# Two rings for the low parts of GpSimd and VectorE, and a batch tile's gathers moved half a chunk forward

## What was changed

GpSimd's low parts get a ring of four slots of their own (`zlow_pool`), VectorE's keep `zlow`, now of two slots, and `low_free` is the number of low passes that must have been done when the same engine's slot comes round. The pieces of a gather start at `layer` 0 of the third chunk (before, at `layer` 1) and end at `layer` 0 of the second chunk of the next tile (before, at `layer` 1); the pieces that the first tile issues keep their places.

```diff
+POOL_LOW_RING = 4
+VECTOR_LOW_RING = 2
...
-GATHER = (0, 5, 11, 16, 22, 27, 34, F)
-GATHERED_AHEAD = 3
+GATHER = (0, 6, 11, 17, 22, 28, 33, F)
+GATHER_AHEAD = 16
+GATHER_SECOND = (GATHER_AHEAD, 22, 28, 34, F)
...
-        zlow = sb("zlow", [128, SPLIT_RING, 2, N], FP32R)
+        zlow_pool = sb("zlow_pool", [128, POOL_LOW_RING, 2, N], FP32R)
+        zlow = sb("zlow", [128, VECTOR_LOW_RING, 2, N], FP32R)
...
-                    self.low_free = self.split - SPLIT_RING
...
+                    same, ring = (pool, POOL_LOW_RING) if self.kind == "P" else (vector, VECTOR_LOW_RING)
+                    self.low_slot = same % ring
+                    self.low_free = 0
+                    if same >= ring:
+                        of = places(self.kind)
+                        position = places("PV").index(of[(same - ring) % len(of)])
+                        self.low_free = len(SPLIT) * ((same - ring) // len(of) + lap) + position + 1
...
             def low_part(grp):
                 pool.wait_ge(high_ready, grp.split)
                 wait_past(pool, low_done, grp.low_free)
-                pool.tensor_tensor(zlow[:, grp.slot, :, :], zfull[:, grp.pool_slot, :, :],
+                pool.tensor_tensor(zlow_pool[:, grp.low_slot, :, :], zfull[:, grp.pool_slot, :, :],
...
             def gather_part(bt, q, layer):
-                part = (2 * (q - 2) + layer - 1) if q >= 2 else GATHERED_AHEAD + 2 * q + layer
-                if part >= 0:
-                    tile = bt + 2 if q >= 2 else bt + 1
-                    if tile_after_next(bt) if q >= 2 else more(bt):
-                        gather(tile, GATHER[part], GATHER[part + 1])
+                part = 2 * ((q + 2) % CPB) + layer
+                if q < 2 and first_tile(bt):
+                    gather(1, GATHER_SECOND[2 * q + layer], GATHER_SECOND[2 * q + layer + 1])
+                elif q < 2 and part < len(GATHER) - 1 and more(bt):
+                    gather(bt + 1, GATHER[part], GATHER[part + 1])
+                elif q >= 2 and tile_after_next(bt):
+                    gather(bt + 2, GATHER[part], GATHER[part + 1])
...
-            gather(1, 0, GATHER[GATHERED_AHEAD])
+            gather(1, 0, GATHER_AHEAD)
...
             def low_part(grp):
                 dve.wait_ge(high_ready, grp.split)
                 wait_past(dve, low_done, grp.low_free)
-                dve.tensor_tensor(zlow[:, grp.slot, :, :], zp[:, :, :],
+                dve.tensor_tensor(zlow[:, grp.low_slot, :, :], zp[:, :, :],
...
+                low = zlow_pool if grp.kind == "P" else zlow
                 for i in range(2):
-                    ins = pe.matmul(bank, whigh[:, k, i, :], zlow[:, grp.slot, i, :], start=False,
+                    ins = pe.matmul(bank, whigh[:, k, i, :], low[:, grp.low_slot, i, :], start=False,
```

More of the change, by code:

```diff
@@ L271, in __init__ @@
                             self.vector_before = n
-        for of_, ring_ in (("W", WHOLE_RING), ("PV", SPLIT_RING), ("P", POOL_RING)):
+        for of_, ring_ in (("W", WHOLE_RING), ("PV", SPLIT_RING), ("P", POOL_RING), ("P", POOL_LOW_RING), ("V", VECTOR_LOW_RING)):
             assert CPB * len(places(of_)) % ring_ == 0
```

## The computation

```python
e = jnp.stack([tbl_0[ids[:, 0]], ..., tbl_38[ids[:, 38]]], axis=1)      # (1024, 39, 16)
h = x = e
for i, (W, b) in enumerate(zip(Ws, bs)):                                # L = 128, three layers
    Wr = W.reshape(F0, Fk, L)
    z = jnp.einsum('bfd,bgd->bfgd', x, h)
    cur = relu(jnp.einsum('bfgd,fgl->bld', z, Wr) + b[None, :, None])
    if i != n - 1:
        h, direct = cur[:, :L // 2], cur[:, L // 2:]
    else:
        direct = cur
    outs.append(direct)
z = concatenate(outs, axis=1).sum(-1)                                   # (1024, 256)
h = relu(concatenate([z, dense_ctx], axis=1) @ W_top1 + b_top1)
y = relu(h @ W_top2 + b_top2) @ W_top3
```

## Baseline

| | |
|---|---|
| time, median of 3 runs | 1362.77 us (1362.3 to 1364.1) |
| the profiled execution's own time | 1366.7 us |
| its span | 1364.9 us |
| mean granted TensorE clock | 0.975 |
| busy: TensorE / VectorE / GpSimd / ScalarE | 1228.6 / 1161.6 / 981.9 / 712.2 us |
| chain that ended last, by engine | PE 45%, DVE 22%, issue 14%, ACT 8%, DMA 5%, POOL 5% |

### Profiler output for the unedited kernel

One profiled execution on the slowest core, in us unless ns is written; L12 is line 12 of the kernel. 1 busy time (PEld: TensorE's weight loads), 2 busy tenths in 40 slices (PEclk: granted clock), 3 DMA queues, 4 the chain that ended last, 5 costly groups with the idle time before them and its releaser, 6 DMA issues.

```text
span 1364.9 us, 15882 instructions
## 1 busy us (share of the span) xinstructions
PE 1228.6 (90%) x4412; PEld 799.4 (59%) x4412; DVE 1161.6 (85%) x1097; ACT 712.2 (52%) x877; POOL 981.9 (72%) x649
## 2 busy tenths in 40 slices
PE   0389799998998989998999989999899998999997
PEld 0245566665665656665666666666566665666665
DVE  2189799997998779999799979999799997999995
ACT  0245655554555455555555565555455646555553
POOL 7678768884886848986689776888488875564663
PEclk9989899998999989999999989999899998999998
DMA  6265666553666435666455556655366663555640
GB/s 162 55 220 197 214 220 205 177 188 106 216 222 222 150 106 191 218 221 223 136 189 181 179 201 220 201 177 180 109 220 221 223 220 108 185 192 178 220 154 1
DMA packets 116267, 245.97 MB, mean 180 GB/s; under 512 B 11314, under 2 KB 23587, under 8 KB 112260
## 3 DMA queue, kind: packets, MB, share of 16 engines
q1 hardware_dynamic: 99364, 238.40, 50.1%
q0 software_dynamic: 9984, 2.58, 2.6%
q10 hardware_dynamic: 6880, 4.53, 1.3%
HBM read 232.68 MB, written 12.78 MB: 180 GB/s over the span
## 4 chain that ended last, share of the span: by engine, by line
PE 45%; DVE 22%; issue 14%; ACT 8%; DMA 5%; POOL 5%; DVEq 1%; ACTq 1%; POOLq 0%; SPq 0%
PE acc L811 15%; PE acc L805 10%; PE acc L821 9%; DVE zfull L690 9%; PE acc L793 7%; ACT zhigh L543 4%; DVE zlow L702 4%; POOL emb L417 4%; DMA emb<-in_tbl,idx 4%; DVE zp L694 4%; ACT h L552 2%; DVE zlast L708 2%; DVE zp L687 2%; POOL zlow L440 1%; DVE ztile L685 1%
## 5 line engine op out<-in xcount | busy, mean ns | idle before, releaser
L440 POOL TENSOR_TENSOR zlow<-zfull,zhigh 128x1024 fp32r<-128x1024 f32 x256 | 609.9, 2397 | 265.1 <-ACT zhigh L543 234.4
L811 PE MATMUL acc<-zhigh,whigh 128*128 128x512 f32 x896 | 399.9, 446 | 65.5 <-ACT zhigh L543 64.4
L417 POOL DMA_INDIRECT emb<-in_tbl,idx x312 | 296.7, 951 | 101.3 <-issue 80.5
L811 PE MATMUL acc<-zhigh,wlow 128*128 128x512 f32 x896 | 362.8, 405 | 0.0
L821 PE MATMUL acc<-zlow,whigh 128*128 128x512 f32 x896 | 321.4, 452 | 5.0 <-POOL zlow L440 5.0
L543 ACT ACTIVATE zhigh<-zp 128x1024 fp32r<-128x1024 f32 x192 | 196.6, 1024 | 213.9 <-DVE zp L694 165.9
L690 DVE TENSOR_TENSOR zfull<-xb,h 128x1024 f32<-128x1024 f32 x256 | 305.9, 1215 | 2.0
L543 ACT ACTIVATE zhigh<-zfull 128x1024 fp32r<-128x1024 f32 x256 | 270.8, 1058 | 62.1 <-DVE zfull L690 48.3
L702 DVE TENSOR_TENSOR zlow<-zp,zhigh 128x1024 fp32r<-128x1024 f32 x192 | 234.2, 1220 | 78.3 <-PE acc L821 54.0
L811 PEld LDWEIGHTS acc<-zhigh,whigh 128*128 128x128 f32 x896 | 175.2, 196 | 159.7 <-ACT zhigh L543 117.5
L694 DVE TENSOR_TENSOR zp<-xb,h 128x1024 f32<-128x1024 f32 x192 | 235.9, 1229 | 12.0
(11 more groups left out here) (84 smaller groups left out, 641.5 us busy)
## 6 DMA issues: line engine op xcount, KB each, us to landing
xb<-x_dram SPq DMA_DIRECT2D x128, 1024.0 KB, 6.5
z<-x_dram SPq DMA_DIRECT2D x31, 1792.0 KB, 9.5
xb<-x_dram SPq DMA_DIRECT2D x32, 768.0 KB, 4.4
x_dram<-xdup SPq DMA_DIRECT2D x32, 390.0 KB
xb<-x_dram SPq DMA_DIRECT2D x64, 128.0 KB, 4.5
emb<-in_tbl,idx POOLq DMA_INDIRECT x312, 4.6
xb<-in_w ACTq DMA_DIRECT2D x14, 128.0 KB
wt_sb<-in_wt ACTq DMA_DIRECT2D x2, 512.0 KB
```

The costliest lines, as they stand in the source:

```text
L417: pool.indirect_dma_start(out=emb[:, f * D:(f + 1) * D], out_offset=None, in_=tables[f], in_offset=bass.IndirectOffsetOnAxis(ap=idx[:, f:f ...
L440: pool.tensor_tensor(zlow[:, grp.slot, :, :], zfull[:, grp.pool_slot, :, :], zhigh[:, grp.slot, :, :].bitcast(FP32), ALU.subtract).then_in ...
L811: ins = pe.matmul(bank, part[:, k, i, :], zhigh[:, grp.slot, i, :], start=False, stop=False)
```

## A guess before measuring

TensorE and VectorE were taken as nearly full in ordinary chunks, with one gather-wait stall in a tile's third chunk. 1362.8 - 37 (stalls) - 5 (rings) + 6 (copies) gave about 1327 us, between 1314 and 1343.

## Measured

New time over old: 0.966, so faster.

| | before | after |
|---|---|---|
| time, median | 1362.53 us (4 runs, 1361.94 to 1364.1) | 1316.43 us (4 runs, 1316.27 to 1316.82) |
| ratio, 95% interval | | 0.966 [0.9644, 0.9677] |
| the profiled execution's own time / span | 1366.7 / 1364.9 us | 1316.41 / 1314.6 us |
| mean granted TensorE clock | 0.975 | 0.994 |
| ScalarE's waits for gathered rows | 43.9 us in 8 | 12.1 us in 2 |

A forecast was written before the change was run, and what follows sets the result against it.

The forecast's parts named there:

- The wait vanishes in six tiles and stays in the first: ScalarE's gathered-row copy, third chunk: issuing about 20 us earlier removes the 5.08 us wait in six tiles; first keeps 6.0 us.
- VectorE regains 6.2 us per tile, 37 us in all: VectorE's low part behind the late copy, third chunk: about 6.2 us regained in each of six tiles, 37 us.
- The rings give 5 us of the 11 us of waits left: VectorE's low-slot waits outside the seven stalls: about 11 us left over the run, 5 us counted as gain from separate rings.
- Give back 1 us per tile, 6 us, for the copies: Third chunk: copies still cost ScalarE about 4 us, delaying some high parts; 1 us per tile, 6 us given back.
- The strongest way to the other side, GpSimd blocked until the buffer is empty and the indices are in: GpSimd's earlier gather blocks, second-half low parts late: new wait about 7 us, about 1374 us; slower by over 0.2%: 0.02.

## Looking back

### Why the prediction was right in its mechanism and 11 us short

The main cause: the last pieces of each gather landed about 5 us after ScalarE wanted the rows, in the third chunk of seven batch tiles, and everything behind ScalarE's copy stood. With the gathers moved alone, the kernel took 1320.01 us against 1362.52 before; with the rings alone, 1351.65. Both together took 1316.43.

- *The wait vanishes in six tiles and stays in the first.* Right: ScalarE's waits on gathered rows went from 43.9 us in eight to 12.1 us in two, the start's 7.1 and the first tile's 5.0. The issue is earlier by half a chunk, and the landing is quicker too: a last piece's gathers took 2.3 us at the median (744 to 756 us of the new kernel) instead of 6.9 (794 to 803 us of the old one), with no 1.75 MB transfer under way beside them. That gathers issued by GpSimd land later beside transfers that another engine issued agrees with the Trainium skill, "DMA: Bandwidth & Descriptors", section "Issuing engines are not separate DMA queues": DMAs of all issuing engines run on the same 16 DMA engines and interleave.
- *VectorE regains 6.2 us per tile, 37 us in all.* Somewhat small for an ordinary tile, and wrong for one. The half chunk with the copies took 28.5 us and the same half of the next chunk 21.2, so an ordinary tile lost 7.3 us there; the 6.2 us was one wait of VectorE and not the whole loss. With the gathers moved alone, ordinary tiles went from 160.30 to 154.30 us, 6.0 each after what the copies still cost, where the sum had 6.2 - 1 = 5.2. The larger miss is that the sum took all six tiles as alike, from rows of one. The third tile was 7.4 us longer than the others, because GpSimd stopped 7.72 us before its 144th gather and its low parts came late. The change moved that gather into the quieter half chunk, where the stop was 3.09 us and the tile lost 0.4 us. With one field of every gather moved to the next piece in the kernel before, which makes the 144th gather the first of its piece, and all else left, the time fell to 1355.25 from 1363.84 us. So the gathers gave 6 x 6.0 + about 7 = 43 us, and alone they measured 42.5.
- *The rings give 5 us of the 11 us of waits left.* Near: on top of the gathers they gave 1320.01 - 1316.43 = 3.6 us, which is the size of the 0.6 us per tile by which they shorten the second half of the first chunk (18.1 to 17.5 us). Alone they gave 10.9, because they also cut VectorE's stall in a third chunk, from 6.19 to 4.54 us at one copy, and with it the half chunk with the copies by about 0.9 us; the moved gathers take that stall away, so the two parts don't add (42.5 + 10.9 is 7.3 above 46.1).
- *Give back 1 us per tile, 6 us, for the copies.* Right in kind and near in size: in the new kernel the half chunk with the copies took 22.6 us and the same half of the next chunk 21.2, 1.4 us more; around one copy, TensorE stood 0.33 and 0.71 us and VectorE 0.35.
- *The strongest way to the other side, GpSimd blocked until the buffer is empty and the indices are in.* It did not come: the one wait of a gather for indices in the new kernel was 2.5 us, before the first gather of all, and the copies were never what a gather in a tile waited for.

The two misses, about 7 us of a stop that was not in the sum and 6 x (6.0 - 5.2) = 4.8 us in the six tiles, make 11.8; the rings fell 1.4 us short of their term; that leaves 10.4 of the 1327 - 1316.4 = 10.6 us.

Left open: what in the queue makes the 144th and the 257th gather stop. The runs show how long: 7.7 to 7.9 us behind gathers issued just before it into busy DMA engines, 3.1 to 3.3 us in the quiet half chunk, 5.6 us at the second stop, and 0.55 us with none just before it. In all six stops above 3 us the gather started 1.8 to 1.9 us after the one before it had landed, whether that took 2.2 or 7.0 us, so the length is set by that landing. Open too is the share of TensorE's clock: its mean granted clock around the fifth copy rose from 0.91 (805 to 845 us) to 1.00 (780 to 820 us), and no run separates what that gave from the rest of the 6.0 us.

### What to carry to other kernels

Here one stage of a loop stood for a late transfer while VectorE and TensorE were nearly full otherwise, and the whole time of the wait came back. In such a case, move the issue to where the transfers have room, and look at the landing time in each half before choosing. Lay the periods of all tiles side by side before multiplying one tile's loss by their number; here one of the six was worth twice the others. Measure a stall as the length of its stage against the same stage undisturbed (28.5 against 21.2 us), and not by one engine's wait (6.2). Buffers that let an engine run ahead did not cure a wait whose source stood ahead of it: the rings alone shortened VectorE's wait from 6.19 to 4.54 us.

### What the runs showed of the hardware that was not expected

- GpSimd's queue of gathers stopped before the 144th gather, for 3.1 to 7.9 us, in each of the five traces where gathers had been issued just before it; in the sixth, where it was the first of its piece, the gap was 0.55 us. Each stop ended 1.8 to 1.9 us after the gather before it had landed. In the kernel with the shorter last piece, where the 257th gather was the seventh of its piece, a second stop of 5.62 us came before it.
- The same gather of 128 rows landed in 2.2 us in one half chunk and in 6.9 us in the other, beside transfers of 1.75 and 1 MB. The Trainium skill, "DMA: Bandwidth & Descriptors", section "Anatomy of one DMA — SWDGE (gpsimd) path", puts the fixed part of such a DMA at about 2.0 us; the 2.2 us agrees. The other 4.7 us came beside the large transfers.
